# Bias, gate and projection of an attention-plus-network block: the bias on VectorE, the gate behind it on GpSimd

## The chip, the cores and the metric

The kernel runs on one core of a Trainium2 chip. Its metric is device time in microseconds, the median of several executions. Beside it there is one profiled execution, from which every row below is read.

The engines are TensorE (matrix products, weight loads beside them), VectorE, ScalarE and GpSimd (elementwise work), and SyncE, whose queue issues the DMAs of this kernel. VectorE and ScalarE can read TensorE's accumulators (PSUM, 8 banks here); GpSimd works from SBUF alone. Each engine runs its own instructions in order and waits on semaphores for the others.

## The reference

For x of shape (4, 2048, 256), with layer norm, a 16-head attention and a three-layer network of plus and minus ones:

```python
xn = _layernorm(x, axis=-1)
s = _L0_attn_ref(xn, w_qkv, b_qkv, w_out, b_out)   # softmax(q k / 4, masked) v, then @ w_out + b_out
g = _silu(_L0_ffn_ref(xn, k0, k1, k2, s0, s1, s2)) # 256 -> 1024 -> 1024 -> 256
x = x + s * g
```

The mask keeps keys at or after the query. What matters for this change is the last line: the output of the attention is projected (`@ w_out`), gets the bias `b_out` (with the value bias folded in), is multiplied by the gate g, and is added to x.

## The kernel before

The program has two parts. The **prologue** (`normalise_and_project`) runs over 16 chunks of 512 tokens. For each it takes statistics on VectorE, normalises, turns the tokens on TensorE, splits them into a high and a low part (`copy_high` on ScalarE, `split_x` on VectorE), and makes queries, keys and values, which go to HBM. The statistics of chunk i+2 (`variance`, `std_of`, `deviation`, `scaled`) are worked in between the steps of chunk i.

The **main phase** (`attend_and_combine`) runs over 16 groups (a batch row and four heads), each of 40 steps. A step is a block of keys for a block of 512 queries. Between the score products (S), the maxima that come before them (M) and the products with the values (PV), the network is worked off in small spans (F). Its 32 pieces of 256 tokens have three layers. The activations of a layer go from PSUM to `u` on ScalarE (L1523) and are split in two on GpSimd (L1301, L1303), and TensorE waits for the split (`u_split`). Layer L2 ends in two banks, from which ScalarE makes `sig` (Exp, L1513) and `z` (L1514). GpSimd adds one, VectorE takes reciprocals, GpSimd multiplies (`gate`, L1311), and the gate is stored.

The order of all this on every engine is one list, which a planner in plain Python writes ahead (`Plan`, with a cost for each instruction, `side_events` with the step at which each side event is due). Each engine runs through that list and does its part of each entry, so an instruction that waits holds up what stands behind it on its engine.

When all four groups of a batch row are done, its four chunks are combined, one for each later group of the main phase, and the last four inside the last group. The stages of a chunk and their steps are in `COMBINE` and, for the last ones, `COMBINE_LATE`:
- `fetch`: gate and tokens x from HBM into `gate` and `xs`, once the output of the chunk before has been stored (L1162).
- `fetch_heads`: the sums of the softmax and the attention output, into `sums` and `heads_T`.
- `bias`, in two halves: GpSimd makes gate times bias in `gated_bias` (L1327) and adds it to `xs` (L1335).
- `invert`: VectorE takes the reciprocals of the sums (L1582); they are stored.
- `spread`: eight DMAs bring them back over 16 partitions each, into `inv` (L1209). `gated_bias` is a view of `inv` (L1045), so `spread` waits for `bias_done` (L1205).
- `scale`, in two halves: GpSimd multiplies `heads_T` by `inv` (L1341).
- `project`, in two halves: TensorE projects (L1458, eight matmuls a half); VectorE multiplies the result by the gate (L1599) and adds it to `xs` (L1601). Then `xs` is stored.

Of the last group three chunks are combined late (numbers 15, 14 and 13, in this order), and chunk 12 is done in part ahead of them (`PARTIAL`: the 12 heads that are known) and finished at the very end (`GATE_PARTIAL`, `last_sums`, `last_project`).

## Time and profile before

| | us |
|---|---|
| median of 3 runs | 2306.75 (2304.43 to 2308.47) |
| the profiled execution, device time | 2308.26 |
| its span, first to last instruction | 2306.4 |
| TensorE busy in the span | 2228.7 (97%) |
| VectorE busy | 1808.4 (78%) |
| ScalarE busy | 1580.3 (69%) |
| GpSimd busy | 912.1 (40%) |

A busy share is an average over the whole span. The prologue takes some 180 us and the main phase the rest. "PEclk" or the clock column is the share of TensorE's full clock that was granted, as a mean over the stretch. A time in brackets behind a row is how long its engine had stood idle, and the arrow names what ended that.

### The profile page before, as it was taken

Reading aid. Unit: us, or ns where it says so; the run is one execution under the profiler, and the core shown is the slowest. Engines: PE = TensorE matmul, PEld = TensorE weight load, DVE = VectorE, ACT = ScalarE, POOL = GpSimd, SP = SyncE. Lnnn points to the kernel's source line nnn. Section 1 sums busy time; section 2 is a strip of 40 time slices with the busy share of each in tenths; the row PEclk is TensorE's granted clock in tenths of the full one; section 3 lists DMA queues with packets and bytes.
Section 4 is the critical chain, followed back from the end, with each engine's and each line's share of the span. In section 5 each row is a group of like instructions: output and inputs, shape, how many; then the busy total and the mean of one; then the engine's idle time right before and its main releaser. Section 6 shows DMA issues by size and latency. Waiting matters only on the chain.

```text
span 2306.4 us, 60918 instructions
## 1 busy us (share of the span) xinstructions
PE 2228.7 (97%) x23760; PEld 1536.8 (67%) x23760; DVE 1808.4 (78%) x4514; ACT 1580.3 (69%) x3199; POOL 912.1 (40%) x1080
## 2 busy tenths in 40 slices
PE   7998999999999999999999999999999999999886
PEld 6887766666666666676676666666666666666553
DVE  7776788888888888888888888788878787888642
ACT  5663567777777777676777677777777675776573
POOL 1005334333343435343444435343443443354433
PEclk9999999999999999999999999999999999999997
DMA  8985102111111313131221312131312212222222
GB/s 306 357 316 174 43 23 57 32 46 41 52 45 38 95 46 93 37 85 54 79 60 44 88 47 82 44 94 42 86 46 52 86 45 72 59 84 70 75 77 80
DMA packets 157844, 193.31 MB, mean 84 GB/s; under 512 B 65276, under 2 KB 102076, under 8 KB 157560
## 3 DMA queue, kind: packets, MB, share of 16 engines
q1 hardware_dynamic: 156600, 189.41, 27.0%
q8 instruction: 191, 3.13, 0.6%
q14 instruction: 93, 0.76, 0.1%
q10 hardware_dynamic: 960, 0.00, 0.0%
HBM read 112.13 MB, written 76.14 MB: 82 GB/s over the span
## 4 chain that ended last, share of the span: by engine, by line
PE 83%; DMA 5%; DVE 4%; POOL 2%; issue 2%; ACT 2%; SPq 2%; ACTq 0%; POOLq 0%; DVEq 0%
PE b_ps L1437 25%; PE b_pv_ps L1403 22%; PE b_ps L1374 15%; PE b_ps L1384 11%; PE b_ps L1433 5%; DMA a_xs<-L_attn_x 3%; PE b_ps L1458 3%; DVE b_part_max L1549 1%; DVE a_stats L397 1%; ACT b_u L1523 1%; DVE a_qk_parts L435 1%; PE a_qk_ps L291 1%; PE b_ps L1391 1%; POOL b_u_lo L1303 1%; ACT b_probs L1492 1%
## 5 line engine op out<-in xcount | busy, mean ns | idle before, releaser
L1492 ACT ACTIVATE b_probs<-b_ps 128x512 f32<-128x512 f32 (+3 forms) x2560 | 1258.2, 537 | 585.0 <-PE b_ps L1374 554.0
L1549 DVE TENSOR_REDUCE b_part_max<-b_ps 128x1 f32<-128x512 f32 x1536 | 971.6, 680 | 175.0 <-PE b_ps L1384 168.4
L1384 PE MATMUL b_ps<-k_kst,k_qst 48*128 48x512 f32 (+3 forms) x2560 | 894.9, 390 | 10.4 <-DVE b_part_max L1546 4.0
L1374 PE MATMUL b_ps<-k_qst,k_kst 50*128 50x512 f32 (+3 forms) x2560 | 891.4, 389 | 1.1 <-ACT b_probs L1492 0.8
L1374 PEld LDWEIGHTS b_ps<-k_qst,k_kst 50*128 50x128 f32 x2560 | 431.7, 185 | 315.2 <-DVE b_part_max L1549 115.5
L1546 DVE CUSTOM_DVE_ANT_0 b_ps<-b_ps,k_mask 128x512 f32<-128x512 f32 (+3 forms) x1024 | 483.2, 512 | 155.6 <-PE b_ps L1384 149.4
L1403 PE MATMUL b_pv_ps<-b_probs,k_vst 128*32 128x512 f32 (+3 forms) x5120 | 598.9, 542 | 1.9 <-issue 1.7
L1437 PE MATMUL b_ps<-b_u_hi,k_w 64*128 64x256 f32 x4096 | 585.8, 280 | 2.4 <-ACT b_u L1523 0.9
L1437 PE MATMUL b_ps<-b_u_lo,k_w 64*128 64x256 f32 x4096 | 584.0, 279 | 0.0
L1384 PEld LDWEIGHTS b_ps<-k_kst,k_qst 48*128 48x128 f32 x2560 | 432.3, 185 | 139.3 <-DVE b_part_max L1549 44.3
L1437 PEld LDWEIGHTS b_ps<-b_u_hi,k_w 64*128 64x128 f32 x4096 | 456.0, 186 | 21.0 <-ACT b_z L1514 4.3
L1437 PEld LDWEIGHTS b_ps<-b_u_lo,k_w 64*128 64x128 f32 x4096 | 455.8, 186 | 9.7 <-issue 0.8
L1303 POOL TENSOR_TENSOR b_u_lo<-b_u,b_u_hi 128x512 fp32r<-128x512 f32 x256 | 329.6, 1287 | 20.8
L1270 POOL TENSOR_SCALAR_AFFINE_SELECT b_probs<-b_probs 128x512 f32<-128x512 f32 x256 | 162.2, 637 | 438.1 <-ACT b_probs L1492 437.3
L1301 POOL CAST b_u_hi<-b_u 128x512 fp32r<-128x512 f32 x256 | 157.4, 615 | 355.4 <-ACT b_u L1523 355.3
L1403 PEld LDWEIGHTS b_pv_ps<-b_probs,k_vst 128*32 128x32 f32 x5120 | 102.5, 108 | 141.3 <-issue 83.2
L1523 ACT ACTIVATE b_u<-b_ps,k_sign 128x512 f32<-128x512 f32 x256 | 161.7, 687 | 33.1 <-PE b_ps L1437 32.2
L1433 PE MATMUL b_ps<-k_w,b_u_hi 64*128 64x256 f32 x1024 | 148.5, 284 | 8.3 <-POOL b_u_lo L1303 6.9
L1437 PE MATMUL b_ps<-b_x_hi,k_w 64*128 64x256 f32 x1024 | 141.8, 284 | 6.2 <-ACT b_u L1523 4.8
L1433 PE MATMUL b_ps<-k_w,b_u_lo 64*128 64x256 f32 x1024 | 146.7, 279 | 0.0
L1546 DVE DVE_READ_ACCUMULATOR2_ANT b_part_max<- 128x1 f32 x1024 | 144.0, 141 | 0.0
L1437 PE MATMUL b_ps<-b_x_lo,k_w 64*128 64x256 f32 x1024 | 142.6, 278 | 0.0
(103 smaller groups left out, 1920.8 us busy)
## 6 DMA issues: line engine op xcount, KB each, us to landing
qk_parts<-a_qk_parts SPq DMA_DIRECT2D x64, 512.0 KB, 3.7
k_kst<-qk_parts SPq DMA_DIRECT2D x384, 64.0 KB, 2.3
k_qst<-qk_parts SPq DMA_DIRECT2D x384, 64.0 KB, 2.3
a_xs<-L_attn_x SPq DMA_DIRECT2D x16, 512.0 KB, 5.9
xn_T<-a_xT SPq DMA_DIRECT2D x16, 512.0 KB, 5.8
v_plain<-a_v_out SPq DMA_DIRECT2D x16, 512.0 KB, 5.6
k_xf<-xn_T SPq DMA_DIRECT2D x32, 256.0 KB, 3.3
b_v_in<-v_plain SPq DMA_DIRECT2D x64, 128.0 KB, 2.6
```

Of the source, the lines that this page charges most:

```text
L1270: pool.affine_select(out=at, in_=at, pattern=[[0, GH], [-1, P]], compare_op=ALU.is_ge, fill=0.0, base=0, channel_multiplier=1).then_inc(ma ...
L1301: pool.tensor_copy(u_hi[:, tiles], slot).then_inc(u_high, 1)
L1303: pool.tensor_tensor(u_lo[:, tiles], slot, u_hi[:, tiles].bitcast(F32), ALU.subtract).then_inc(u_split, 1)
L1374: pe.matmul(dst[:, 0:cols], keys, qst[rows, c, pair, 0:cols], start=True, stop=True).then_inc(s_ready, 1)
L1384: pe.matmul(dst[:, 0:CHUNK - k1], qst[rows, c, pair, i * P:(i + 1) * P], kst[rows, k_slot(kc, g % 2), pair, k1:CHUNK], start=True, stop=Tr ...
L1403: mm = pe.matmul(pv_ps[h * VW:(h + 1) * VW, 0:cols], vst[:, kb // TT, kb % TT, h, :], probs[:, s % P_SLOTS, h, 0:cols], start=start, stop= ...
L1433: mm = pe.matmul(dst[:, 0], x_parts[part][rows, f, n * P:(n + 1) * P], kept.w2[rows, f, :], start=first, stop=last)
L1437: mm = pe.matmul(dst[:, tile], w[rows, f, m * P:(m + 1) * P], x_parts[part][rows, f, :], start=first, stop=last, skip_group_check=True)
L1492: act.activation(probs[:, s % P_SLOTS, h, 0:cols], ps[:, banks[place, 0][0], 0:cols], ACT.Exp, scale=HD ** -0.5).then_inc(exp_done, 1)
L1523: act.activation(u[:, (split + n) % U_SLOTS], f_bank(use, n), ACT.Relu, scale=kept.sign[:, layer:layer + 1]).then_inc(f_read, 1)
L1546: dve.tensor_tensor_reduce(src, src, mask[:, 0:CHUNK - k0 % CHUNK], 1.0, -3.0e38, ALU.add, ALU.max, dst).then_inc(ring_read, 1)
L1549: dve.tensor_reduce(dst, src, AX_X, ALU.max).then_inc(ring_read, 1)
```

## The change

1. The projection's VectorE step adds the bias: one add from PSUM into `heads_T` (for chunk 12's part, into `partial`), signalled by `based` or `partial_done`. The multiply by the gate and the add to `xs` move to GpSimd, behind it, as a new stage `finish` in two halves (`finish_last` for chunk 12). The stage `bias` and its tile view `gated_bias` are gone, and with them the wait of `spread`.
2. `fetch_heads` comes first and waits for `y_ready` of the chunk before; `fetch` comes a step (late: half a step) behind it. The due steps in `COMBINE`, `COMBINE_LATE` and the list of late chunks are changed.
3. In the prologue `copy_high` goes ahead of `std_of` on ScalarE, and `split_x` ahead of `deviation` on VectorE.
4. For the gate ScalarE copies both banks to `z` first, then takes one Exp over `z` in SBUF. The planner's costs follow.

```diff
@@ prologue, ScalarE
+                if left:
+                    copy_high(i + 1, 1 - par)
                 if left > 1:
                     std_of(i + 2)
-                if left:
-                    copy_high(i + 1, 1 - par)
@@ prologue, VectorE
                 low(3)
+                if left:
+                    split_x(i + 1, 1 - par)
                 if ahead:
                     deviation(i + 2)
-                if left:
-                    split_x(i + 1, 1 - par)
@@ stages and their steps
-COMBINE = (("fetch", 0), ("fetch_heads", 0), ("bias", 2), ("invert", 3), ("spread", 5), ("scale", 7), ("project", 10))
-COMBINE_LATE = (("fetch", 0), ("fetch_heads", 0), ("bias", 2), ("invert", 2), ("spread", 4), ("scale", 6),
-                ("project", 8))
+COMBINE = (("fetch_heads", 0), ("fetch", 1), ("invert", 3), ("spread", 5), ("scale", 8), ("project", 11), ("finish", 13))
+COMBINE_LATE = (("fetch_heads", 0), ("fetch", 0.5), ("invert", 2), ("spread", 3), ("scale", 5), ("project", 7),
+                ("finish", 8))
...
-GATE_PARTIAL = (("fetch", 0), ("bias", 2))
+GATE_PARTIAL = (("fetch_last", 0), ("finish_last", 2))
...
-    chunks += [(base - 14, last - 1, COMBINE), (base + 4, last, PARTIAL), (base + 12, last + 3, COMBINE_LATE),
-               (base + 21, last + 2, COMBINE_LATE), (base + 30, last + 1, COMBINE_LATE), (base + 37, last, GATE_PARTIAL)]
+    chunks += [(base - 14, last - 1, COMBINE), (base + 4, last, PARTIAL), (base + 11, last + 3, COMBINE_LATE),
+               (base + 21, last + 2, COMBINE_LATE), (base + 31, last + 1, COMBINE_LATE), (base + 36, last, GATE_PARTIAL)]
@@ planner
-                if what == "fetch" and self.due:
+                if what in ("fetch", "fetch_heads") and self.due:
...
-            self.clock["DVE"] += 0.7
...
-                self.release[bank] = self.reads("ACT", self.clock["PE"], self.EXP, 900)
-            self.clock["POOL"] = max(self.clock["POOL"], self.release[taken[-1]]) + 1.0
+                self.release[bank] = self.reads("ACT", self.clock["PE"], self.EXP, 340)
+            self.clock["ACT"] += 0.75
+            self.clock["POOL"] = max(self.clock["POOL"], self.clock["ACT"]) + 0.8
@@ SyncE
                 elif what == "fetch_heads":
                     e, i = arg
+                    if e == PARTIAL_HEADS + 1:
+
+                        sp.wait_ge(partial_done, 2)
+                    elif e > 0:
+
+                        sp.wait_ge(y_ready, 2 * (e - (e > PARTIAL_HEADS)))
...
-                    if e != PARTIAL_HEADS:
-                        sp.wait_ge(bias_done, 2 * (t + 1))
...
+                elif what == "finish":
+                    e, i, half = arg
+                    if half == 1:
+                        sp.wait_ge(y_ready, 2 * (e + 1))
                         sp.dma_start(tokens(out_t, i), xs[:]).then_inc(y_stored, DMA)
@@ GpSimd
+                elif what == "finish":
...
                     pool.wait_ge(fetched, (e + 1) * FETCHES * DMA)
+                    pool.wait_ge(based, 2 * e + half + 1)
+                    pool.tensor_tensor(projected(half), projected(half), gate[:, rows], ALU.mult).then_inc(gated, 1)
                     pool.wait_ge(gated, 2 * e + half + 1)
+                    pool.tensor_tensor(xs[:, rows], xs[:, rows], projected(half), ALU.add).then_inc(y_ready, 1)
@@ ScalarE, end of L2
                             act.wait_ge(f_ready, F_BANKS * use + n + 1)
-                            act.activation(sig[:, n], f_bank(use, n)[:, 0], ACT.Exp, scale=kept.gate_scale[:, 3:4])
                             act.activation(z[:, n], f_bank(use, n)[:, 0], ACT.Identity, scale=kept.gate_scale[:, 2:3]
                                            ).then_inc(f_read, 1)
+
+                        act.wait_ge(f_read, F_BANKS * (use + 1))
+                        act.activation(sig[:], z[:], ACT.Exp, scale=-1.0).then_inc(sig_raised, 1)
@@ VectorE
-                    dve.wait_ge(bias_done, 2 * (t + 1))
-
-                    dve.wait_ge(scaled, KH * (e + 1))
-                    dve.tensor_tensor(gated_bias[:, rows], src, gate[:, rows], ALU.mult).then_inc(ring_read, 1)
+                    dve.tensor_tensor(dst, src, bo[:].unsqueeze(1).to_broadcast([P, FPU, H]), ALU.add).then_inc(ring_read, 1)
                     dve.wait_ge(ring_read, uses)
-                    dve.tensor_tensor(xs[:, rows], xs[:, rows], gated_bias[:, rows], ALU.add).then_inc(y_ready, 1)
+                    dve.sem_inc(done, 1)
```

## Rows read from the trace of the kernel before

**Rows 1.** The page: span, busy time and share of each engine, instructions.

```profile
span 2306.4 us, 60918 instructions
PE 2228.7 (97%) x23760; PEld 1536.8 (67%) x23760; DVE 1808.4 (78%) x4514; ACT 1580.3 (69%) x3199; POOL 912.1 (40%) x1080
```

**Rows 2.** Stretches: length, busy time per engine (PE, PEld, DVE, ACT, POOL), clock, DMA.

```profile
60.00:150.00 90.00, 84.09 (x497) 72.40 (x495) 68.83 (x213) 59.98 (x105) 0.00 (x0) 1.00 0.97 361
...
2221.00:2245.70 24.70, 22.41 (x212) 13.19 (x212) 3.32 (x5) 16.28 (x37) 7.98 (x9) 1.00 0.33 106
2245.70:2260.20 14.50, 7.60 (x32) 6.01 (x32) 1.38 (x2) 2.92 (x6) 6.12 (x6) 0.65 0.07 18
...
2278.50:2293.90 15.40, 8.44 (x52) 4.94 (x50) 2.76 (x4) 2.02 (x6) 7.05 (x8) 0.78 0.28 82
2293.90:2306.40 12.50, 4.25 (x12) 2.53 (x12) 6.96 (x9) 0.60 (x1) 3.61 (x3) 0.72 0.25 84
```

**Rows 3.** Timeline of TensorE: start us, us, instructions, [idle before <-what ended it].

```profile
1949.09 3.75 PE L1458 MATMUL b_ps<-b_wo,b_heads_T 128*128 128x256 f32 x8 [3.77 <-POOL b_heads_T L1341]
...
2221.59 3.69 PE L1458 MATMUL b_ps<-b_wo,b_heads_T 128*128 128x256 f32 x16 [1.00 <-POOL b_heads_T L1341]
...
2252.60 0.58 PE L1433 MATMUL b_ps<-k_w,b_u_hi 64*128 64x256 f32 x2 [6.93 <-POOL b_u_lo L1303]
...
2254.82 5.47 PE L1458 MATMUL b_ps<-b_wo,b_heads_T 128*128 128x256 f32 x16
...
2285.47 3.75 PE L1458 MATMUL b_ps<-b_wo,b_heads_T 128*128 128x256 f32 x8 [6.95 <-POOL b_heads_T L1341]
```

**Rows 4.** The chain that ended last, from 2215 us: start us, us, what.

```profile
2217.67 1.30 POOL b_gt L1311
...
2226.76 2.93 DMA out<-b_xs
...
2230.09 5.15 DMA b_xs<-L_attn_x
...
2240.64 0.32 SPq L1209
...
2244.97 2.30 DMA b_inv<-inv_sums
```

**Rows 5.** Timeline of GpSimd (POOL), the last 60 us.

```profile
2247.41 1.26 POOL L1341 TENSOR_TENSOR b_heads_T<-b_heads_T,b_inv 128x512 f32<-128x512 f32 x1 [6.84 <-DMA b_inv<-inv_sums]
...
2278.09 1.26 POOL L1311 TENSOR_TENSOR b_gt<-b_z,b_sig 128x512 f32<-128x512 f32 x1
...
2293.25 1.78 POOL L1335 TENSOR_TENSOR b_u<-b_u,b_v_in 128x512 f32<-128x512 f32 x1
```

**Rows 6.** Groups by line: count | busy us, mean ns | idle before, releasers.

```profile
L1327 POOL TENSOR_TENSOR b_inv<-b_gate,b_bo 128x512 f32<-128x512 f32 x30 | 38.6, 1288 | 31.9 <-DMA b_xs<-L_attn_x 31.9
...
L1514 ACT ACTIVATE b_z<-b_ps,k_gate_scale 128x256 f32<-128x256 f32 x64 | 31.1, 486 | 0.0
...
L1601 DVE TENSOR_TENSOR b_xs<-b_xs,b_inv 128x512 f32<-128x512 f32 x30 | 21.9, 731 | 1.0
...
L1599 DVE TENSOR_TENSOR b_inv<-b_ps,b_gate 128x512 f32<-128x512 f32 x30 | 20.7, 690 | 72.4 <-PE b_ps L1458 71.9
```

**Rows 7.** SyncE's queue (SPq), the eight loads of `spread` for the last late chunk.

```profile
2276.69 3.59 SPq L1209 DMA_DIRECT2D b_inv<-inv_sums  x8
```

**Rows 8.** Timeline of VectorE, end of the prologue and end of the kernel.

```profile
158.40 0.17 DVE L410 RECIPROCAL a_inv<-a_std 128x4 f32<-128x4 f32 x1
...
159.28 1.28 DVE L429 TENSOR_TENSOR a_xT_lo<-a_turned,a_xT_hi 128x512 fp32r<-128x512 f32 x2
...
2293.22 0.69 DVE L1601 TENSOR_TENSOR b_xs<-b_xs,b_inv 128x512 f32<-128x512 f32 x1
```

**Rows 9.** Waits: engine and line <- what it waited for: us, times, longest.

```profile
PEld b_ps L1437 <- ACT b_z L1514: 4.3, 9, 1.1
...
PEld b_ps L1374 <- DVE b_inv L1599: 3.4, 4, 0.8
```

More of the change, by code:

```diff
@@ L601, in side_events @@
             e = heads if what in ("fetch_heads", "invert", "spread", "scale") else tokens
-            if what in ("bias", "scale"):
+            if what == "finish_last":
+                out += [(t + gap + half, 1.0 + 0.001 * n, what, half) for half in range(2)]
+            elif what == "fetch_last":
+                out.append((t + gap, 3.7, what))
+            elif what in ("finish", "scale"):
                 out += [(t + gap + half, 1.0 + 0.001 * n, what, e, i, half) for half in range(2)]
@@ L605, in side_events @@
                 out += [(t + gap + half, 1.0 + 0.001 * n, what, tokens, heads, i, half) for half in range(2)]
-            elif what == "spread":
-                out.append((t + gap, 3.7 + 0.001 * n, what, tokens, heads, i))
             else:
                 out.append((t + gap, 3.7 + 0.001 * n, what, e, i))
-        tokens += stages is not PARTIAL
+        tokens += stages not in (PARTIAL, GATE_PARTIAL)
         heads += stages is not GATE_PARTIAL
@@ L729, in beside @@
             else:
-                if what == "fetch" and self.due:
+                if what in ("fetch", "fetch_heads") and self.due:
                     self.whole_array()
-                if what in ("bias", "scale", "place_v", "gate"):
-                    self.clock["POOL"] += {"bias": 2.5, "scale": 1.3, "place_v": 0.5, "gate": 1.3}[what]
+                if what in ("finish", "finish_last", "scale", "place_v", "gate"):
+                    self.clock["POOL"] += {"finish": 2.5, "finish_last": 2.5, "scale": 1.3, "place_v": 0.5, "gate": 1.3}[what]
                 elif what in ("recip", "invert"):
@@ L1043, in attend_and_combine @@
         sums = sb("sums", [P, HEADS * CHUNK // P])
-        gated_bias = inv[:].rearrange("p k n -> p (k n)").rearrange("p (t h) -> p t h", h=H)
         partial = v_in[:].rearrange("p c t w -> p (c t w)").rearrange("p (t h) -> p t h", h=H)
@@ L1098, in chunk_of, with projected @@
             return CPB - 1 - c
+        def projected(half):
+            return heads_T[:, :, half * PIECE:(half + 1) * PIECE]
         def f_bank(use, n):
@@ L1316, in _ @@
                         pool.tensor_copy(bv_wide[:, k, :], bv[:, k:k + 1].to_broadcast([P, P])).then_inc(bv_spread, 1)
-                elif what == "bias":
+                elif what == "finish":
                     e, i, half = arg
@@ L1320, in _ @@
                     pool.wait_ge(fetched, (e + 1) * FETCHES * DMA)
-                    pool.wait_ge(bias_added, 1)
-                    if e < NCHUNK - 1:
-                        if e >= PARTIAL_HEADS:
-                            pool.wait_ge(scaled, KH * (e + 1))
-                        at, tokens = gated_bias[:, rows], xs[:, rows]
-                        pool.tensor_tensor(at, gate[:, rows], bo[:].unsqueeze(1).to_broadcast([P, FPU, H]), ALU.mult
-                                           ).then_inc(gated, 1)
-                    else:
-                        pool.wait_ge(partial_done, 2)
-                        at, tokens = partial[:, rows], last_xs[:, rows]
-                        pool.tensor_tensor(at, last_gates[half], at, ALU.mult).then_inc(gated, 1)
-                    pool.wait_ge(gated, 2 * e + half + 1)
-                    pool.tensor_tensor(tokens, tokens, at, ALU.add).then_inc(bias_done, 1)
+                    pool.wait_ge(based, 2 * e + half + 1)
+                    pool.tensor_tensor(projected(half), projected(half), gate[:, rows], ALU.mult).then_inc(gated, 1)
+                    pool.wait_ge(gated, 2 * e + half + 1)
+                    pool.tensor_tensor(xs[:, rows], xs[:, rows], projected(half), ALU.add).then_inc(y_ready, 1)
+                elif what == "finish_last":
+                    half, = arg
+                    rows = slice(half * FPU, (half + 1) * FPU)
+                    pool.wait_ge(last_fetched, FETCHES * DMA)
+                    pool.wait_ge(partial_done, 2)
+                    pool.tensor_tensor(partial[:, rows], partial[:, rows], last_gates[half], ALU.mult).then_inc(kept_gated, 1)
+                    pool.wait_ge(kept_gated, half + 1)
+                    pool.tensor_tensor(last_xs[:, rows], last_xs[:, rows], partial[:, rows], ALU.add).then_inc(kept_added, 1)
                 elif what == "scale":
@@ L1617, in _ @@
                     dve.wait_ge(last_projected, half + 1)
-                    dve.wait_ge(bias_done, 2 * NCHUNK)
+                    dve.wait_ge(kept_added, 2)
                     dve.tensor_tensor(partial[:, rows], src, last_gates[half], ALU.mult).then_inc(last_gated, 1)
                     dve.wait_ge(last_gated, half + 1)
-                    dve.tensor_tensor(last_xs[:, rows], last_xs[:, rows], partial[:, rows], ALU.add).then_inc(y_ready, 1)
+                    dve.tensor_tensor(last_xs[:, rows], last_xs[:, rows], partial[:, rows], ALU.add).then_inc(last_y, 1)
 def build(nc, a, out):
```

51 lines of the change are left out of this document (22 added, 29 removed).

## The prediction

> **What bounds the kernel now.** I read the page first. TensorE is busy 97% of a span of 2306.4 us and VectorE 78% [rows 1]. So an edit that only frees VectorE, ScalarE or GpSimd can pay only where TensorE waits. The second view is the table of stretches, to find those places [rows 2]. In the prologue (60 to 150 us) the DMA engines are 97% busy at 361 GB/s while TensorE is not full: that stage runs at the pace of its DMAs. The last 60 us are another matter: TensorE works 7.60 of 14.50 us in one stretch and 8.44 of 15.40 us in another, at mean granted clocks of 0.65 and 0.78 (a mixture of the two levels, 2.4 and 1.2 GHz), where the stretch before has 1.00.
>
> The third view is TensorE's timeline, to see what ends those gaps [rows 3]. One wait of 6.93 us ends with GpSimd's split of a network tile, one of 6.95 us with GpSimd's scaling of `heads_T`. After the first the 16 matmuls of a projection take 5.47 us, where the same 16 took 3.69 us at full clock. After the second, 8 take 3.75 us.
>
> The fourth view is the chain that ended last, to see why GpSimd is late [rows 4]. Between two of the late chunks it runs through the store of the finished tokens (2.93 us), the fetch of the next tokens (5.15 us), the bias work on GpSimd, and only then the eight loads of `spread` (from 2240.64) and their landing. `spread` stands behind the bias because `inv` and `gated_bias` are the same memory (L1045) and L1205 waits for `bias_done`. GpSimd's timeline ends the story: it waits 6.84 us for that landing at 2247.41 [rows 5], and the split that TensorE needs is queued behind it. In the last 12.50 us [rows 2] only the closing chain runs.
>
> **The change, part by part.** All sums are against the profiled execution: 2308.26 us of device time, of which the span is 2306.4 us, so 1.9 us lie around it. The median of the runs is 2306.75 us. I subtract savings from that median.
>
> *Gate behind the projection.* VectorE did a multiply and an add for each of 30 halves, 690 and 731 ns [rows 6]. It now does one add from PSUM (the same shape as the multiply, so 0.69 us) and loses 30 x 0.731 = 21.9 us of work. GpSimd did a multiply and an add for each half at about 1.29 us [rows 6] and does as many now, later: 0 us of work. No DMA is added. What moves: `spread` loses its wait for the bias, and `fetch_heads` goes ahead of `fetch` and waits for `y_ready`, now raised by GpSimd. Three late chunks count; I call them A, B and C.
>
> A: the fetch of its heads comes one step earlier, its projection two steps. The wait of 1.00 us before it [rows 3] goes: 1.0 us.
>
> B: I walk its new chain in the old time scale. Projection A moves to about 2216. GpSimd still has the gate of an earlier piece in hand until 2219 (2217.67, [rows 4]), then two halves of 2 x 1.29 us, so `y_ready` is at about 2225. Then the out store and the heads are issued (1 us), `fetch` waits out the store (2.9 us, [rows 4]) with the store of the inverses behind it on SP's queue, which lands behind the loads of heads, gate and tokens (such a load took 5.15 us to land, [rows 4]): about 2233. The eight loads of `spread` take 3.59 us to issue [rows 7] and 2.30 us to land [rows 4], two scalings 2.5 us: ready at 2241. TensorE arrives there at about 2244, so the chain is hidden with 3 us to spare. The splits are no longer queued behind a late landing. The stretch from 2245.7 to 2260.2 (14.5 us) then holds only its work: 3.69 us of projection and about 1.2 us of network and scores. Saved: 14.5 - 4.9 = 9.6 us. What is late next is C.
>
> C: everything before it is 10.6 us earlier. Projection B ends at about 2249, `y_ready` is 4 us behind (half 0's work overlaps half 1's projection), the inverses are stored at about 2262.5, `spread` has landed at 2268. GpSimd has a second bound: the mask and the gate of the last piece (2278.09, [rows 5]) stand ahead of the scaling in its order and come with TensorE's steps: 2278.09 - 10.6 + 1.26 = 2268.8. Two scalings and a mask make it 2272. TensorE arrives at 2278.5 - 10.6 = 2267.9 and waits 4.1 us where it waited 6.95. Half 0 goes back from 3.75 to 1.85 us. Saved: 2.85 + 1.9 = 4.7 us. Ends: 8.8 us if the wait goes altogether, 0 if the chain is 5 us longer than I make it.
>
> The end behind C should not grow. `finish_last` needs the fetch of the last tokens, up to 5.2 us behind the gate [rows 4]. Its first half stands ahead of the last mask on GpSimd, and I get both within a microsecond of 2276. C's own gate work (5.2 us) then runs beside the closing chain. The tail in sum: 1.0 + 9.6 + 4.7 = 15.3 us.
>
> *Twelve earlier chunks.* VectorE's 21.9 us are worth between nothing (it idled 72.4 us before these multiplies, [rows 6]) and all of them. I take 3 us, near the low end, because the waits for the multiply that the trace puts down are 3.4 us [rows 9]. One projection waited 3.77 us for scaling at 1949 and then ran at 3.75 instead of 1.85 us [rows 3]. Projections move one step later against `spread`, and a step is some 2126 us of main phase over 640 steps, 3.3 us, so up to 5.7 us go: I take 4, with 0 as the low end.
>
> *The gate's banks.* Two copies to `z` first, then one Exp of 512 columns from SBUF. The second bank is free after two reads of 0.49 us [rows 6] and not four, up to 1.0 us sooner, 32 times; ScalarE's total stays near. The waits put down to these copies are 4.3 us in 9 cases [rows 9], and that is the upper end. The lower end is 0; I take 2. The planner's new charges reorder the whole main phase as well. That can add or remove waits of the size of the one at 1949; I put this at 0, plus or minus 5 us (an estimate from that size).
>
> *Prologue.* `split_x` moves ahead of five small steps, from 159.28 to 158.40 in the last chunk that has them ([rows 8]; 16 chunks run, 14 have these steps). On ScalarE `copy_high` goes ahead of `std`, and nothing else is queued between. In the steady state the gain is nothing, because the DMAs set the pace. For the last chunks, where TensorE sets it, 0.9 us. Upper end: the 3% in which the DMAs were not busy, over some 110 us, or 3 us.
>
> Sum: 15.3 + 3 + 4 + 2 + 0.9 = 25.2 us. I take off 0.5 us for the end: there GpSimd's add at 2293.25 took 1.78 us [rows 5], where such instructions take 1.29 [rows 6], while VectorE's add of two SBUF tiles began at 2293.22 [rows 8], and the change puts C's gate work beside VectorE's closing adds (L1622), which are on the path. 2306.75 - 24.7 = 2282.0 us.
>
> **One rule against the change.** The Trainium skill, "SBUF — State Buffer" (section "SBUF: two separate sides"), says that a VectorE operation with two SBUF inputs and a GpSimd operation that reads SBUF share a port pair, which one of them holds for its whole instruction while the other is blocked. The trace agrees so far as the pair at 2293 goes: 0.5 us lost. By the rule a closing add could lose a whole GpSimd instruction and not 0.5 us: rival 4.
>
> **The rivals.**
> 1. *The chain of B or C does not close.* It has two GpSimd halves and a wait for the store in it that the old one had elsewhere. For it: SP's queue is in order, and the inverses' store stands behind `fetch`. Against: B has 3 us to spare. If B slips by 3 us beyond its slack and C's wait stays whole, the tail gives 1.0 + 4 + 0 and the rest as above: some 15 us in all, 2292; without the rest, 2301.
> 2. *GpSimd becomes the link (slower).* In each earlier chunk `finish` waits for the projection, with masks and network splits queued behind it and TensorE behind those. If GpSimd reaches it before the projection is done, each half costs up to 2.57 us of TensorE. It decides once more than half of the 24 halves hit: 13 x 2.57 = 33 us against 24.7 saved, 2315. Against: `finish` is placed two steps (6.6 us) behind its projection, and GpSimd is busy 40% [rows 1].
> 3. *The edit does nothing that shows.* The new order brings as many new waits as the tail loses; 2304.
> 4. *The port pair at the end.* VectorE's closing adds meet C's gate work on GpSimd. If each of the two loses a whole GpSimd instruction, 2 x 1.29 us [rows 6] come back, less the 0.5 already taken: 2284.
>
> **How the numbers follow.** Forecast 0.66, rival 1 0.14, rival 2 0.10, rival 3 0.05, rival 4 0.05. The forecast's own range is 2270 (C's wait gone: 4.1; VectorE 5 more; order 3) to 2292. To hold 8 in 10 it must take in most of rival 1: 2270 to 2299. A measurement of this kernel tells about 0.2% (4.6 us) from no change. Faster than 2302.1: forecast, rival 4 and rival 1, 0.85. Within: rival 3 and a little of rival 2, 0.06. Slower: 0.09.
>
> **What would show it.** Right: the waits of 6.93 and 1.00 us before the late projections are gone, projection B takes about 3.7 us at a clock of 1.00, the wait before C is 3 to 5 us, and its first 8 matmuls take about 1.9 us. The steady prologue keeps its DMAs 97% busy, and the main phase up to 2100 us is 5 to 12 us shorter. Wrong: a GpSimd wait for VectorE's new add with a mask or split behind it; the wait before B still there; or a main phase no shorter, or shorter by 20 us, which would mean that VectorE's time counts more than I give it.

## The result, and the profile after

The changed kernel takes 2299.68 us (median of 8 runs, 2297.50 to 2302.34), the kernel before, beside it, 2307.11. The ratio is 0.9971, with a 95% interval of 0.9960 to 0.9981: 7 us faster, where I had forecast 24.7, with a range that ended at 7.8. The profiled execution took 2300.55 us, its span 2298.8. The page's totals hardly differ from [rows 1]:

```profile
span 2298.8 us, 60884 instructions
PE 2231.0 (97%) x23760; PEld 1536.0 (67%) x23760; DVE 1791.4 (78%) x4484; ACT 1571.3 (68%) x3167; POOL 908.8 (40%) x1080
```

VectorE does 17 us less; TensorE is as busy as before. The groups of the edited lines, which answer to [rows 6] (count | busy us, mean ns | idle before):

```profile
L1327 POOL TENSOR_TENSOR b_heads_T<-b_heads_T,b_gate 128x512 f32<-128x512 f32 x30 | 38.4, 1280 | 7.2 <-DVEq L1599 7.2
...
L1515 ACT ACTIVATE b_z<-b_ps,k_gate_scale 128x256 f32<-128x256 f32 x64 | 26.8, 475 | 6.0 <-PE b_ps L1435 5.7
L1597 DVE TENSOR_TENSOR b_heads_T<-b_ps,b_bo 128x512 f32<-128x512 f32 x30 | 20.8, 692 | 62.9 <-PE b_ps L1460 62.6
L1519 ACT ACTIVATE b_sig<-b_z 128x512 f32<-128x512 f32 x32 | 20.2, 631 | 1.0
```

VectorE's add from PSUM takes the 0.69 us that I gave it, and GpSimd's gate has lost its wait of 31.9 us for the tokens' load. The stretches that answer to [rows 2] (60 to 150, then the tail from projection A on; columns as there):

```profile
60.00:150.00 90.00, 82.92 (x490) 71.47 (x489) 68.06 (x205) 59.37 (x102) 0.00 (x0) 1.00 0.95 351
2215.20:2239.80 24.60, 24.57 (x260) 16.05 (x260) 2.52 (x6) 16.48 (x38) 12.44 (x13) 1.00 0.41 117
2239.80:2254.50 14.70, 10.14 (x65) 6.61 (x68) 0.69 (x1) 5.62 (x11) 8.68 (x8) 0.77 0.07 20
2254.50:2273.20 18.70, 18.70 (x156) 6.46 (x156) 4.54 (x10) 16.38 (x36) 5.89 (x7) 1.00 0.50 146
2273.20:2286.00 12.80, 8.43 (x55) 4.67 (x53) 1.38 (x2) 3.37 (x9) 9.03 (x9) 0.87 0.21 66
2286.00:2298.80 12.80, 4.56 (x12) 2.50 (x12) 7.96 (x8) 0.00 (x0) 5.35 (x5) 0.70 0.24 82
```

The two hollow stretches of the tail are still there, less hollow (10.14 of 14.70 and 8.43 of 12.80 us of TensorE). Its timeline, which answers to [rows 3], has the projections A, B (two halves) and C (two halves), and ahead of them a wait that the kernel before did not have:

```profile
2159.30 0.79 PE L1386 MATMUL b_ps<-k_kst,k_qst 48*128 48x512 f32 x1 [4.82 <-DMA k_qst<-qk_parts]
...
2215.23 3.72 PE L1460 MATMUL b_ps<-b_wo,b_heads_T 128*128 128x256 f32 x16
...
2244.38 3.75 PE L1460 MATMUL b_ps<-b_wo,b_heads_T 128*128 128x256 f32 x8 [4.56 <-POOL b_heads_T L1343]
2252.49 1.99 PE L1460 MATMUL b_ps<-b_wo,b_heads_T 128*128 128x256 f32 x8
...
2276.81 3.14 PE L1460 MATMUL b_ps<-b_wo,b_heads_T 128*128 128x256 f32 x8 [3.60 <-POOL b_heads_T L1343]
2281.77 1.99 PE L1460 MATMUL b_ps<-b_wo,b_heads_T 128*128 128x256 f32 x8
```

A's wait is gone, C's fell from 6.95 to 3.60. B's wait is there under another name, and half 0 runs for 3.75 us, at a granted clock of 0.50, where half 1 takes 1.99 at 1.00. SyncE's queue says where B's wait comes from (the part between A's store and the spread for B):

```profile
2225.89 0.39 SPq L1231 DMA_DIRECT2D out<-b_xs  x1
...
2228.98 0.32 SPq L1169 DMA_DIRECT2D b_gate<-gate  x1
2229.34 0.43 SPq L1170 DMA_DIRECT2D b_xs<-L_attn_x  x1
2229.82 0.51 SPq L1205 DMA_DIRECT2D inv_sums<-b_sums  x1
2235.99 3.59 SPq L1213 DMA_DIRECT2D b_inv<-inv_sums  x8
```

`fetch` waits until A's store has landed, its 1 MB goes out, then the small store of the inverses, on which `spread` waits 6.2 us.

**Where the time went, by steps.** A step has four scores matmuls, so the start of step t is that of matmul 4t + 1 of its line in TensorE's timeline. The table gives, for each profiled kernel, how much later (+) or earlier (-) a step starts than in the kernel before, each counted from its own step 0. (Step 0 itself lay between 0.1 us earlier and 4.5 us later than in the profile of before, with either prologue.) Ratios are of the timed runs.

| kernel | 200 | 480 | 600 | 604 | 632 | end | ratio (95%) |
|---|---|---|---|---|---|---|---|
| after | +16.1 | +13.7 | -3.3 | +4.2 | -5.2 | -9.5 | 0.9971 (0.9960-0.9981) |
| e1, gate's instructions alone | -0.3 | -0.3 | -0.4 | -0.4 | -1.7 | -0.3 | 1.0003 (0.9992-1.0013) |
| e2, gate's charges alone | +19.4 | +29.6 | +20.4 | +21.6 | +18.7 | +20.2 | 1.0107 (1.0094-1.0120) |
| e3, after without gate part | +1.0 | -4.0 | -17.8 | -7.3 | -7.8 | -10.5 | 0.9937 (0.9924-0.9949) |
| e4, after, prologue of before | +15.9 | +13.6 | -3.4 | +4.2 | -5.6 | -9.7 | 0.9971 (0.9961-0.9981) |
| g1, after, release 700 | +5.8 | -2.8 | -9.0 | -1.0 | -6.4 | -11.4 | 0.9951 (0.9937-0.9965) |
| g2, after, bound 90 | +3.2 | +5.1 | -13.1 | -6.6 | -14.7 | -18.6 | 0.9923 (0.9911-0.9935) |
| g4, before, bound 90 | +2.0 | -0.4 | -11.0 | -9.6 | -16.9 | -16.5 | 0.9922 (0.9911-0.9934) |
| h1, edit, order of before | -0.3 | -1.7 | -9.3 | -5.0 | -3.2 | -0.6 | 1.0004 (0.9994-1.0013) |
| h4, h1 with its end mended | -0.4 | -1.2 | -9.8 | -6.4 | -3.4 | -1.9 | 0.9999 (0.9990-1.0009) |
| h2, h1, late loads | -0.2 | -0.7 | -7.5 | -3.9 | -9.4 | -10.9 | 0.9952 (0.9936-0.9967) |

The changed kernel loses 16 us in its first five groups, four of them without a projection, wins them back by step 600, loses 7.5 in four steps, and ends 9.5 ahead. (Of the 16 a part is work done early: at step 200 it has run 82 matmuls of the network more than the kernel before. By step 480 the counts are equal, and 13.7 us remain.) So three questions: what costs 16 us at the start, what the projection edit is worth, what holds the tail.

### The profile page after: what moved, and what is told of

Same layout as the page of the kernel before. It is cut to its first block, busy times and chain, and to the rows that moved or that the text cites. A ratio compares the mean times of both kernels' runs of the same rounds, so it can differ in the third digit from the quotient of the medians.

```text
span 2298.8 us, 60884 instructions
## 1 busy us (share of the span) xinstructions
PE 2231.0 (97%) x23760; PEld 1536.0 (67%) x23760; DVE 1791.4 (78%) x4484; ACT 1571.3 (68%) x3167; POOL 908.8 (40%) x1080
## 4 chain that ended last, share of the span: by engine, by line
PE 84%; DMA 5%; DVE 4%; issue 2%; POOL 2%; ACT 2%; SPq 1%; ACTq 0%; POOLq 0%; DVEq 0%
PE b_ps L1439 26%; PE b_pv_ps L1405 23%; PE b_ps L1376 15%; PE b_ps L1386 11%; PE b_ps L1435 5%; DMA a_xs<-L_attn_x 4%; PE b_ps L1460 2%; ACT b_u L1527 1%; DVE a_stats L397 1%; DVE a_qk_parts L435 1%; PE b_ps L1393 1%; DVE b_part_max L1553 1%; ACT b_probs L1494 1%; PE a_qk_ps L291 0%; SPq L113 0%
## 5 line engine op out<-in xcount | busy, mean ns | idle before, releaser
L1386 PE MATMUL b_ps<-k_kst,k_qst 48*128 48x512 f32 (+3 forms) x2560 | 890.4, 392 | 10.9 <-DMA k_qst<-qk_parts 5.8
L1439 PE MATMUL b_ps<-b_u_hi,k_w 64*128 64x256 f32 x4096 | 577.5, 281 | 1.2 <-ACT b_z L1515 0.5
L1439 PE MATMUL b_ps<-b_u_lo,k_w 64*128 64x256 f32 x4096 | 574.8, 279 | 0.0
L1439 PEld LDWEIGHTS b_ps<-b_u_hi,k_w 64*128 64x128 f32 x4096 | 444.5, 186 | 22.6 <-issue 5.6
L1439 PEld LDWEIGHTS b_ps<-b_u_lo,k_w 64*128 64x128 f32 x4096 | 443.2, 186 | 10.8 <-issue 1.0
```

What stands on the lines that cost most here:

```text
L1386: pe.matmul(dst[:, 0:CHUNK - k1], qst[rows, c, pair, i * P:(i + 1) * P], kst[rows, k_slot(kc, g % 2), pair, k1:CHUNK], start=True, stop=Tr ...
L1439: mm = pe.matmul(dst[:, tile], w[rows, f, m * P:(m + 1) * P], x_parts[part][rows, f, :], start=first, stop=last, skip_group_check=True)
```

## The experiments

### The gate's part and the prologue, taken apart

e1 is the kernel before with these instructions (and GpSimd waiting for `sig_raised`), the planner's charges left as they were:

```diff
-    act.activation(sig[:, n], f_bank(use, n)[:, 0], ACT.Exp, scale=kept.gate_scale[:, 3:4])
     act.activation(z[:, n], f_bank(use, n)[:, 0], ACT.Identity, ...).then_inc(f_read, 1)
+act.wait_ge(f_read, F_BANKS * (use + 1))
+act.activation(sig[:], z[:], ACT.Exp, scale=-1.0).then_inc(sig_raised, 1)
```

e2 is the kernel before with the charges alone:

```diff
-    self.release[bank] = self.reads("ACT", self.clock["PE"], self.EXP, 900)
-self.clock["POOL"] = max(self.clock["POOL"], self.release[taken[-1]]) + 1.0
+    self.release[bank] = self.reads("ACT", self.clock["PE"], self.EXP, 340)
+self.clock["ACT"] += 0.75
+self.clock["POOL"] = max(self.clock["POOL"], self.clock["ACT"]) + 0.8
```

e3 is the changed kernel with both taken back; e4 is the changed kernel with `std_of` ahead of `copy_high` and `deviation` ahead of `split_x` again.

> The kernel before with the new gate instructions alone: ScalarE copies both banks (two Identity), then one Exp of 512 columns from SBUF, and GpSimd waits for that Exp. The planner's charges are the old ones, so TensorE's order is that of before, matmul for matmul. Theory 1 (the planner's new charges reordered the work, and the order is what made the groups 1 to 4 of the changed kernel some 17 us longer): the instructions cost or save next to nothing, 2304 to 2308 us, and step 200 starts within 2 us of before. Theory 2 (the new sequence itself delays the probabilities, as ScalarE now holds a single long Exp and a wait on its own copy): step 200 starts 10 to 18 us later than before, 2315 to 2323 us.

> The kernel before with the planner's new charges for the gate alone (bank free after 340 columns instead of 900, ScalarE 0.75 us more, GpSimd 0.8 us after it); every instruction is the old one, only TensorE's order differs, from step 5 on. Theory 1 (order): step 200 starts 10 to 18 us later than before and 2315 to 2323 us in all. Theory 2 (the instructions): within 3 us of before, 2304 to 2310 us.

> The changed kernel without its gate part: old gate instructions and old charges, so the prologue edit and the projection edit remain. Both theories: the loss of the groups 1 to 4 goes; if all of it goes, step 200 starts within 3 us of before and the time is 2299.7 - 17 = 2283 us (my forecast without the gate's 2 us was 2284). If the loss stays (2296 to 2303 us), neither the gate's instructions nor its charges made it, and the projection's changed charges, which reorder the work too, are the suspects.

> The changed kernel with the prologue's order of before on ScalarE and VectorE. If the new order gains the 0.9 us of the forecast: 2300.6 us. If it costs, as the first scores matmul of the changed kernel suggests, which starts 1.8 us later than before: 2298 us. Third possibility, that it does nothing: 2299.7 us and the first scores matmul still 1 to 2 us later than before, for another reason.

Measured: 2307.82, 2332.16, 2292.98 and 2300.76 us, before 2307.49 beside them. The instructions are worth nothing (1.0003). The charges alone cost 25 us, more than expected (2315 to 2323 us): not one instruction differs, only the order. Without the gate part the changed kernel is 0.9937, so that part costs it 7 to 8 us, and by e1 and e2 this comes through the planner. The loss up to step 200 is gone in e3 as expected, but the time is 10 us above the expected 2283: of 17.8 us won by step 600 it loses 10.5 in the next four steps, in which TensorE waits 7.95 us for a load of queries. The prologue gives nothing that shows: the same ratio with and without it.

The loss can be seen in a count of scores matmuls between 440 and 680 us, four to a step. First before, then after, then e2 (length, TensorE's busy us in this line and the count, clock, DMA):

```profile
440.00:680.00 240.00, 113.40 (x320) 1.00 0.17 45
```

```profile
440.00:680.00 240.00, 106.92 (x305) 1.00 0.17 45
```

```profile
440.00:680.00 240.00, 106.03 (x303) 1.00 0.16 43
```

Some four steps fewer in the same time, at full clock and with the DMAs as little busy as before. e1, with the order of before, has 320.

### Why the new order is longer

The planner lets the network run at most 60 matmul pairs (`SLACK`) ahead of its pace; beyond that, network work is not put in between. By the planner's own count of pairs the early release (340 columns) keeps the network at 58 to 61 pairs ahead from step 30 to step 140; with the old one it is there only from step 30 to step 60. g1 changes one number of the changed kernel, g2 another, g4 is the control:

```diff
-    self.release[bank] = self.reads("ACT", self.clock["PE"], self.EXP, 340)   (g1)
+    self.release[bank] = self.reads("ACT", self.clock["PE"], self.EXP, 700)
-    SLACK, QUANTUM = 60, 1                                                    (g2, g4)
+    SLACK, QUANTUM = 90, 1
```

> The changed kernel with one number of the planner changed: a gate's bank counts as free after 700 columns instead of 340 (before: 900). The instructions are those of the changed kernel. Theory (the early release lets the planner run the network ahead until it is 60 matmul pairs ahead of its pace, the most that it allows itself; from then on it has no network work to put between the rows, and TensorE waits for their banks): with 700 the network stays under that bound, step 200 starts 9 to 12 us earlier than in the changed kernel, and the time is that of the kernel without the gate part, 2290 to 2295 us. Rival (any new order costs, it is a draw): the loss by step 200 stays within 3 us of that of the changed kernel, 2297 to 2302 us.

> The changed kernel, with the planner's bound on how far the network may run ahead of its pace raised from 60 pairs to 90 and nothing else. Theory (the bound is what makes the new charges dear): step 200 starts 13 to 18 us earlier than in the changed kernel, that is within 4 us of before, and 8 to 13 us reach the end: 2287 to 2292 us. Rival (the loss comes with the early release itself, because the bank is in truth not free so soon): less than 4 us earlier, 2296 to 2300 us.

> Control: the kernel before with the bound raised to 90 pairs. There the network comes near the bound of 60 only around steps 40 to 70. Theory: little to gain, step 200 within 3 us of before and 2302 to 2308 us. If this too gains 10 us or more, the bound was a cost of the kernel before already, and the loss of the changed kernel is not explained by it.

Measured: 2299.17, 2292.64 and 2292.20 us, before 2310.87 beside them (ratios in the table). In g2 step 200 starts 12.9 us earlier than in the changed kernel, and the same window holds 313 scores matmuls:

```profile
440.00:680.00 240.00, 111.37 (x313) 0.99 0.17 46
```

g1 starts step 200 10.3 us earlier than the changed kernel, as expected, but gains only some 5 us in all (0.9971 to 0.9951, where the intervals touch), and 5 to 10 were expected. So up to step 200 the bound is what makes the new charges dear, and there the control did as expected (+2.0). How TensorE loses the time is not shown. It is hardly idle time: from step 0 to step 480 both kernels run 17338 matmuls (before, then after; columns as in [rows 2]).

```profile
198.60:1749.30 1550.70, 1541.14 (x17338) 1052.64 (x17337) 1273.42 (x3142) 1106.69 (x2261) 657.10 (x784) 1.00 0.21 58
```

```profile
200.40:1764.70 1564.30, 1552.18 (x17338) 1056.81 (x17336) 1263.70 (x3126) 1099.89 (x2237) 655.74 (x783) 1.00 0.20 57
```

The changed kernel takes 13.6 us longer for them, and its idle time has grown by 2.6 (9.6 to 12.1). The control, however, gained 18 us in all, where at most 5 were expected: 11 us between steps 480 and 600, 7 between 604 and 632. By the condition that I had set, the bound is then no explanation of the whole loss; it was a cost of the kernel before already, later on. What holds is narrower: each of these new orders moved the time, by 5 to 25 us, also in places that have nothing to do with the edit.

### What the projection edit is worth

h1 is the changed kernel without its gate part, with another order: the planner of before lays out every matmul, mask and network pair, and the new stages are put in beside them: TensorE's order is that of before, matmul for matmul. h4 puts C's `finish` directly behind its projection; in h1 its store had come last. h2 is h1 with `fetch` behind `spread` in the last three projections.

```diff
-order, banks = Plan().made()
+order, banks = order_of_before(False)     (h2: True)
...
+        if what == "bias":
...
+            continue
...
+        if what == "project" and i != last:
+            waiting.append((step // GH + (1 if step // GH >= early else 2), ("finish", t, i, half)))
```

> The prologue edit and the projection edit with TensorE's order of before: the planner of before lays out every matmul, mask and network pair, and the new stages are put in beside them (the finish one or two steps behind its projection, the heads ahead of the loads of gate and x). Theory A (the edit is worth what the prediction summed for it without any new order, 15.3 in the tail, 3 and 4 before it): ratio 0.990, 2285 us. Theory B (it is the order that gains, and in the tail the chain of B and C closes again, rival 1): the wait at 1949 stays, and the tail gives 3 to 8 us: ratio 0.9965 to 0.9985, 2299 to 2304 us.

> The kernel of h1 (both edits but the gate's, TensorE's order of before) with the finish of chunk C directly behind its projection, so that its store goes out ahead of the last two, as in the changed kernel. If h1's 1.0004 hid a gain behind that late store: 2.5 to 4 us less, ratio 0.9982 to 0.999. If the edit is worth 15 us in the tail or 22 in all it would be below 0.9935, which h1 speaks against.

> The kernel of h1 with the loads of gate and x behind the spread of the inverses in the last three projections. If the trip of the inverses is what TensorE waits for ahead of B and C there too, 4 to 7 us less than h1; if the chain is bound elsewhere, within 2 us of h1.

Measured: 2309.49 (before 2308.80), 2306.99 (before 2307.68) and 2297.60 us (before 2308.80). With TensorE's order of before, the projection edit gives nothing in all: 1.0004 and 0.9999. Both expectations of h1 (0.990, and 0.9965 to 0.9985) missed, and h4 finds no gain hidden behind h1's last store. This nothing is a sum: by step 600 the edit has won 9 to 10 us, and it loses them again. In h4 3.4 us go between steps 603 and 604 (in h1 4.3), where TensorE now waits for queries whose loads stand on SP behind the store that waits for `finish` (before, that store waited for VectorE's add alone):

```profile
2148.73 0.49 PE L1850 MATMUL b_ps<-k_kst,k_qst 48*128 48x512 f32 x1 [2.07 <-DMA k_qst<-qk_parts]
```

The other 4.5 us go in small steps after it. And the late waits, where the gain was to come from, are still there. TensorE's timeline of h1 repeats [rows 3] almost to the digit, though the bias is off the way:

```profile
2220.91 3.69 PE L1921 MATMUL b_ps<-b_wo,b_heads_T 128*128 128x256 f32 x16 [1.02 <-POOL b_heads_T L1804]
...
2252.79 0.58 PE L1896 MATMUL b_ps<-k_w,b_u_hi 64*128 64x256 f32 x2 [6.36 <-POOL b_u_lo L1769]
2255.01 5.54 PE L1921 MATMUL b_ps<-b_wo,b_heads_T 128*128 128x256 f32 x16
...
2285.43 3.75 PE L1921 MATMUL b_ps<-b_wo,b_heads_T 128*128 128x256 f32 x8 [6.66 <-POOL b_heads_T L1804]
```

SyncE's queue of h1, ahead of C, shows what holds them (the lines for A's chain look the same):

```profile
2265.85 0.47 SPq L1692 DMA_DIRECT2D out<-b_xs  x1
2271.31 0.34 SPq L1630 DMA_DIRECT2D b_gate<-gate  x1
2271.69 0.43 SPq L1631 DMA_DIRECT2D b_xs<-L_attn_x  x1
2272.17 0.50 SPq L1666 DMA_DIRECT2D inv_sums<-b_sums  x1
2276.68 3.60 SPq L1674 DMA_DIRECT2D b_inv<-inv_sums  x8
```

The store of the tokens (5.5 us until it has landed), then the loads, then the inverses' store (4.5 us), then the spread. The first two were links of the old chain too [rows 4]; the edit took out only the bias behind them. In h2 the same queue reads:

```profile
2256.31 0.47 SPq L1692 DMA_DIRECT2D out<-b_xs  x1
2257.74 0.34 SPq L1666 DMA_DIRECT2D inv_sums<-b_sums  x1
2262.16 3.61 SPq L1674 DMA_DIRECT2D b_inv<-inv_sums  x8
2265.86 0.37 SPq L1630 DMA_DIRECT2D b_gate<-gate  x1
```

The inverses go out 1.4 us behind the tokens' store instead of 6.3, TensorE's wait of 6.36 falls to 2.04 and that of 6.66 to 2.85, and the kernel is 12 us faster than h1 (0.9952 to 1.0004), where 4 to 7 were expected.

### The two places on SP in the changed kernel

f2 makes the same move in the changed kernel, f6 leaves out the inverses' trip for B and C (their spread reads the inverses of A, which are in memory already, so that its output is not the function's), and f1 moves the `finish` of the chunk around step 599 behind the loads of the last group's queries and keys:

```diff
-COMBINE_LATE = (("fetch_heads", 0), ("fetch", 0.5), ("invert", 2), ("spread", 3), ("scale", 5), ...   (f2)
+COMBINE_LATE = (("fetch_heads", 0), ("invert", 2), ("spread", 3), ("fetch", 3.5), ("scale", 5), ...
-sp.wait_ge(inv_stored, (e + 1) * DMA)                                                                (f6)
-src = scratch.inv[i].rearrange(...)
+own = e <= PARTIAL_HEADS + 1
+sp.wait_ge(inv_stored, (e + own) * DMA)
+src = scratch.inv[i if own else LAST_CHUNK + CPB - 1].rearrange(...)
...
+gap += 2 * (what == "finish" and t == base - 14)                                                      (f1)
```

> The changed kernel, but in the last three projections SP issues the 1 MB of gate and x loads behind the spread of the inverses instead of ahead of the store of the inverses. Nothing else moves. Theory (rival 1 of the prediction is what happened: the waits of 4.56 us ahead of projection B and 3.60 us ahead of C are the trip of the inverses, whose store SP issued late at 2229.82 and which landed 6.15 us later behind the loads): the store of B is issued by 2229.3 and lands within 2.5 to 4 us, the spread begins near 2232.5, the wait ahead of B falls to about 1 us and its half clock ends: 2294 to 2297 us. Rival (the loads come too late in their new place, and GpSimd waits for them ahead of the gate of B, which puts the fetch for C later): 2299 to 2302 us.

> The changed kernel, but for projections B and C the spread of the inverses does not wait for the store of their own inverses: it reads those of projection A, which are in memory already (so B and C are scaled by the inverses of A, and their outputs are not the reference's). The store is still made, the DMAs are the same. Theory (the chain over the inverses' trip is what TensorE waits for): the waits of 4.56 and 3.60 us go to under 1 us each, and the end comes 7 to 10 us earlier, 2290 to 2293 us. Rival (the waits come from elsewhere: the load of the heads, the scaling, the wait of the fetch for the finish before): less than 3 us, 2297 to 2300 us.

> The changed kernel, but the finish of the chunk that is projected around step 599 stands two steps later in the order, behind the loads of the last group's queries and keys on SP (in the changed kernel SP waited for that finish, stored the chunk's output and only then issued the six loads of queries, and TensorE waited 4.82 us for them at 2159.30 with the clock at 0.72 around it). TensorE's order is the same. Theory (this wait is a cost of the projection edit): the 4.82 us go, step 604 starts 6 to 9 us earlier, and 3 to 8 us of it reach the end: 2292 to 2297 us. Rival (the time comes back by itself, as the changed kernel regained 6.7 us between steps 610 and 614): the wait goes, but the end stays, 2298.5 to 2300.5 us.

f2 took 2294.38 us (0.9949, 0.9936 to 0.9962; before 2306.05), 5 us less than the changed kernel, and the inverses' trip for B fell from 6.2 to 3.1 us, as expected. Its queue, and the first halves of B and C on TensorE:

```profile
2229.38 0.32 SPq L1205 DMA_DIRECT2D inv_sums<-b_sums  x1
2232.50 3.59 SPq L1213 DMA_DIRECT2D b_inv<-inv_sums  x8
2236.19 0.37 SPq L1169 DMA_DIRECT2D b_gate<-gate  x1
```

```profile
2240.75 1.96 PE L1460 MATMUL b_ps<-b_wo,b_heads_T 128*128 128x256 f32 x8 [1.32 <-POOL b_heads_T L1343]
...
2269.74 3.44 PE L1460 MATMUL b_ps<-b_wo,b_heads_T 128*128 128x256 f32 x8 [2.42 <-POOL b_heads_T L1343]
```

B's wait went from 4.56 to 1.32 us and its half 0 from 3.75 to 1.96. f6 took 2293.98 us (0.9951, 0.9937 to 0.9965): its waits are 3.08 and 2.43 us, not under 1. Expected were 7 to 10 us less, and it gave about 5. The trip is not the whole chain. For B, the eight loads of the spread themselves stand behind the 1 MB in f6 and take 4.80 us to issue; f2 moves the 1 MB behind the trip and the spread. For C, another bound is left in both, the one that the prediction named second: GpSimd's scaling stands behind a mask, which waits for ScalarE. In f2:

```profile
2265.89 0.64 POOL L1275 TENSOR_SCALAR_AFFINE_SELECT b_probs<-b_probs 128x512 f32<-128x512 f32 x1 [5.75 <-ACT b_probs L1494]
2266.50 1.28 POOL L1343 TENSOR_TENSOR b_heads_T<-b_heads_T,b_inv 128x512 f32<-128x512 f32 x1
```

The scaling begins directly behind that mask, with no wait for the inverses, and C still waits 2.42 us.

f1 took 2298.15 us (0.9961, 0.9946 to 0.9976), no better than the changed kernel within the intervals. The wait for the queries is gone and step 604 comes 7.1 us earlier, but step 610 is back at 2.9 us behind the kernel before. A wait for VectorE's maxima has taken its place:

```profile
PE b_ps L1387 <- DVE b_part_max L1554: 3.6, 1, 3.6
```

The rival of f1 is what happened.

### Together

f3 is e3 with the moves of f1 and f2, h3 is e3 with that of f2 alone, g3 is g2 with both, i1 is f3 with the bound at 90.

> The changed kernel without its gate part (2293.0 us in the runs before), with the two moves of f1 and f2 in SP's order. If the two waits are real and do not overlap with anything: the wait for the queries' load, 7.9 us in that kernel at 2145, goes, and so do some 4 us ahead of projection B: 2281 to 2284 us, about where my forecast for these two parts was. If the time is regained elsewhere in either case: 2288 to 2293 us.

> The changed kernel without its gate part (ratio 0.9937) with the loads of gate and x behind the spread, and without the other move on SP. Both moves together gave 0.9884. If the loads behind the spread are worth here what they gave the changed kernel (5.3 us): 0.9914, 2288 us, and the loads of the queries ahead of the finish gave the other 7 to 8. If the move of the finish gives nothing here either, as with the changed kernel: 0.9884 to 0.989, 2280 us.

> The kernel of the raised bound (90 pairs) with the two moves in SP's order of the runs before (the finish behind the loads of queries and keys; the loads of gate and x behind the spread). If the gains add up as they did without the gate part (13.9 us for the two moves): 2274 to 2279 us, the lowest so far; if the order decides what the moves are worth, as with the changed kernel (5.3 us and under 3): 2280 to 2285 us.

> The best kernel so far (no gate part, loads behind the spread, finish behind the loads of queries and keys; ratio 0.9884) with the bound raised from 60 to 90 pairs. The changed kernel gained 11 us by the bound and the kernel before 18. If the bound is a cost here too: 0.980 to 0.985, 2263 to 2274 us. If it only undoes what the gate's charges did, and the late waits are gone already: within 3 us of 0.9884, 2277 to 2284 us.

| kernel | us | ratio (95%) |
|---|---|---|
| f3 | 2279.12 | 0.9884 (0.9870-0.9899) |
| h3 | 2282.71 | 0.9892 (0.9876-0.9909) |
| g3 | 2282.17 | 0.9879 (0.9866-0.9892) |
| i1 | 2278.65 | 0.9872 (0.9856-0.9888) |

The loads behind the spread are worth 10 us here (0.9937 to 0.9892) and the move of the `finish` next to nothing (0.9892 to 0.9884, inside the intervals), so the first expectation of h3 missed and the second came within its interval. The raised bound adds nothing that can be told from f3. All four beat both kernels, by 25 to 30 us against before (1 less the ratio, times 2307).

## Why the prediction was wrong

**The sum, by its terms.** *Tail* (15.3 forecast): from step 600 to the end the changed kernel wins 6.2 us (-3.3 to -9.5). The step that failed is "the chain is hidden with 3 us to spare", and it failed at both ends. I had the inverses landed at about 2233; they landed at 2235.97, and B could start at 2244.38 and not at 2241. And I had TensorE arrive there "at about 2244"; it stood idle from 2239.82 on, because B's projection is due a step earlier in the new list (`project` at 7 and not 8) and its halves now come ahead of steps 629 and 630, where both stood behind them. I had moved A for the new steps, but not B. With TensorE at 2244 the late landing would, by these numbers, have cost 0.4 us; together the two cost 4.56 us and half 0's full clock. The landing is rival 1, with its argument (SP's queue is in order, and the inverses' store stands behind `fetch`). I had given it 0.14 because my walk left 4 us (2228.9 to 2233) from the landing of A's store to that of the inverses, less than the 5.15 us that I had quoted for one such load; it took 7.0 (2228.98 to 2235.97). f2 and h2 show the loads' place alone to be worth 5 and 12 us. A's 1.0 us was right, and C's wait near (3.60 for 4.1), but half 0 of C took 3.14 us, at a mean granted clock of 0.60, and not 1.85.

*Twelve earlier chunks* (3 + 4 forecast): with the order fixed, 9 to 10 us are won by step 600 (h1, h4). The size was near, the reason mostly not. Some 6 us of it come at 1797 to 1804. There the kernel before stalls (clock 0.54): VectorE waits 3.7 us for the row sums, loaded behind gate and x, and TensorE waits for VectorE's maximum behind it:

```profile
1797.25 0.55 DVE L1582 RECIPROCAL b_sums<-b_sums 128x64 f32<-128x64 f32 x1 [3.67 <-DMA b_sums<-sums]
...
1798.51 0.79 PE L1384 MATMUL b_ps<-k_kst,k_qst 48*128 48x512 f32 x1 [3.17 <-DVE b_part_max L1546]
```

The same stretch, first before, then h4:

```profile
1797.00:1804.00 7.00, 5.49 (x32) 3.40 (x34) 4.40 (x13) 1.79 (x3) 5.03 (x4) 0.54 0.52 135
```

```profile
1797.00:1804.00 7.00, 7.00 (x80) 4.23 (x76) 3.84 (x19) 5.35 (x11) 0.61 (x1) 1.00 0.51 130
```

In h4 VectorE does not wait there. By these rows it is the heads' fetch ahead of the other loads that pays, not VectorE's 21.9 us; no run moves that fetch alone. The wait at 1949 is 2.0 us in h4. In g4, which has no edit of the projection at all, that wait is gone and so is the stall at 1797, with the loads in their old order: both stalls belong to the order of before, and another order does away with them too.

*The gate's banks* (2, and 0 plus or minus 5 for the planning): the instructions gave 0 and the planning cost 7 to 8 us. Not the mechanism failed here but the size that I gave to replanning: e2 shows 25 us. I had named it and then put zero on it. Without the gate's part the forecast was 22.7 us, and e3 measured 14.5.

*Prologue* (0.9): nothing that shows (e4). The steady stage has its DMAs 95% busy, at 351 GB/s, where it had 97% and 361 [rows 2]; that the order there gains nothing fits DMAs that set the pace, as the prediction said. For the last chunks no 0.9 us can be seen beside the scatter of step 0.

*A step that was missing*: `finish` now stands ahead of the loads of queries on SP, and TensorE waited 4.82 us for them. I had asked what queues behind `finish` on GpSimd and not what queues on SP behind the store that waits for it. In the changed kernel its price in the sum is small, since f1 shows most of it coming back by step 610; in h1 and h4 the 3.4 to 4.3 us lost there do not come back.

*The end* (0.5 taken off): a VectorE multiply on the closing chain took 1.43 us beside GpSimd's gate of C, where its twin took 0.42:

```profile
2288.96 1.43 DVE L1609 TENSOR_TENSOR b_sums_T<-b_sums_T,b_z 128x256 f32<-128x256 f32 x1
...
2292.09 0.42 DVE L1609 TENSOR_TENSOR b_sums_T<-b_sums_T,b_z 128x256 f32<-128x256 f32 x1
```

```profile
2288.84 1.26 POOL L1327 TENSOR_TENSOR b_heads_T<-b_heads_T,b_gate 128x512 f32<-128x512 f32 x1
```

GpSimd held from 2288.84 to 2290.10, and VectorE ended 0.29 us behind it, so it did most of its 0.42 us of work after GpSimd had let go. That agrees with the rule that the prediction cited from the Trainium skill ("SBUF — State Buffer", section "SBUF: two separate sides"): one engine holds the shared port pair for its whole instruction. The cost was 1.0 us, between my 0.5 and rival 4.

**Signs and other rivals.** Two of the signs that I had named for being wrong are there: the wait before B, and a main phase no shorter (at step 587, near 2100 us, it is 0.7 us longer, by the gate's charges). Rival 2 (GpSimd becomes the link) did not happen: the `finish` steps waited for VectorE five times, 7.2 us in all by the row of their group above, where the rival needed 33. Rival 3 (the edit does nothing that shows) is what h1 and h4 give in all for the edit with its order held fixed. The gain of 7 us is thus the sum of a new order and new places for the stages (e3, 14.5 us) and of the gate's charges (minus 7 to 8). Which of e3's places gives how much was not tried one by one.

## What to carry to other kernels

Where a planner writes the order, test an edit with the order held fixed and the new order with the edit left out: here the edit was worth 0 in all, the order between +25 and -18 us, and a limit in the planner that is reached (60 pairs) decided part of it. When a chain runs over memory, walk the issuing queue line by line: taking the bias out of the chain gave nothing while a small store stood behind 1 MB of loads, and moving those loads gave 5 to 12 us. When due steps change, move the arrival of the engine that waits as well as the chain that it waits for. After moving a wait, look at which queue carries the next transfer that somebody needs.

## What the runs showed that I had not expected

The time from issue to landing of the inverses' store went with what stood ahead of it in its queue: 6.2 us behind 1 MB of loads (2229.82 to 2235.99), 3.1 when issued three microseconds behind the loads of the heads alone (f2, 2229.38 to 2232.50), and 1.5 in f2's next chain, five behind them (2258.29 to 2259.78). And the start of step 0 moved by up to 4.5 us from one profiled kernel to the next with the same prologue, so that a difference of that size between two profiles, counted from the span's start, says nothing of the change.
